# GpSimd waits, behind every second chunk's gathers, until that chunk's rows have landed

## What was changed

After it has issued the four gathers of chunk 1, 3 or 5 of a round, GpSimd waits on the chunk's own semaphore until all the rows of that chunk have landed, and only then goes on. Each of the three has a register of GpSimd's that counts by 64. Nothing else differs.

```diff
@@ -1209,6 +1209,9 @@
                                     kv[:, u * W + slot, :], None, kv_dram[l],
                                     bass.IndirectOffsetOnAxis(ap=idx[:, u, slot:slot + 1], axis=0),
                                     bounds_check=N - 1, oob_is_err=False).then_inc(kv_sem[c], 16)
+                            if c % 2:
+                                landed[c].wait()
+                                settle(pool)
                         for c in range(CPS):
                             if c == 0:
                                 gather(c)
@@ -1217,6 +1220,7 @@
                                 gather(c)
                             pool.nop()
 
+                    landed = {c: Passed(pool, kv_sem[c], LANDED) for c in range(1, CPS, 2)}
                     released = Passed(pool, s["outx" if l else "var1"])
                     blocks = Blocks(pool)
                     with pool.Fori(0, NB) as b:
```

## What the kernel has to compute

```python
# layers 0 and 1 (in layer 2: mod_k = K[src] + 0.2 * rel, 4 heads, no feed-forward)
k = (xn @ wk[l] + bk[l]).reshape(n, H, DH)
v = (xn @ wv[l] + bv[l]).reshape(n, H, DH)
scores = jnp.einsum('ehd,ehd->eh', q[dst], k[src]) * scale
m = jax.ops.segment_max(scores, dst, num_segments=n)
ex = jnp.exp(scores - m[dst])
z = jax.ops.segment_sum(ex, dst, num_segments=n)
attn = ex / z[dst]
agg = jax.ops.segment_sum(attn[:, :, None] * v[src], dst, num_segments=n)
...
h = h + (agg.reshape(n, TD) @ wo[l] + bo[l]) - bo[l] * 0
xn2 = _layernorm(h, ln2_g[l], ln2_b[l])
ffn = jax.nn.gelu(xn2 @ w1[l] + b1[l], approximate=False) @ w2[l] + b2[l]
```

## Baseline

| | before |
|---|---|
| time, median of 3 runs (lowest to highest) | 5122.44 us (5120.97 to 5128.49) |
| the profiled execution's own time | 5124.19 us |
| span of the profile | 5122.5 us |
| mean granted TensorE clock | 0.805 |
| busy: PE, VectorE, ScalarE, GpSimd | 73%, 73%, 36%, 61% of the span |
| gathers of K and V | 2616, in 654 chunks (218 a layer) |
| gathers run in the span | from 586 us to 5073 us |

### One profiled run, no edit

How to read it: one execution, slowest core, us unless ns; L and a number is a source line. 1 busy time by engine, 2 the same in 40 slices (tenths; PEclk the granted TensorE clock), 3 DMA queues, 4 the chain that set the end, 5 groups by cost and what they waited for, 6 DMA issues and landing times. The chain is left out here.

```text
span 5122.5 us, 98945 instructions
## 1 busy us (share of the span) xinstructions
PE 3738.8 (73%) x17128; PEld 2821.3 (55%) x17129; DVE 3723.0 (73%) x6299; ACT 1851.6 (36%) x4006; POOL 3121.5 (61%) x3165
## 2 busy tenths in 40 slices
PE   8865467888888898277777888887466666666665
PEld 6432245666666666256666666665344555555544
DVE  6623377777777775577777777774699999888876
ACT  3532122333344445023333443444233333333333
POOL 0151367777777763577777776662677777666653
PEclk9877678888999999688888888898666666766666
DMA  3442666766666663566666665562566655555542
GB/s 117 170 134 84 152 172 192 205 196 188 198 205 189 186 197 110 167 183 206 204 196 189 212 202 183 175 186 86 149 178 191 181 174 165 164 165 149 144 134 73
DMA packets 370070, 864.59 MB, mean 169 GB/s; under 512 B 146801, under 2 KB 159559, under 8 KB 370006
## 3 DMA queue, kind: packets, MB, share of 16 engines
q0 software_dynamic: 246192, 731.47, 48.7%
q1 hardware_dynamic: 123496, 131.61, 8.0%
q10 hardware_dynamic: 318, 0.84, 0.0%
HBM read 791.84 MB, written 143.30 MB: 183 GB/s over the span
## 5 line engine op out<-in xcount | busy, mean ns | idle before, releaser
L1208 POOL DMA_INDIRECT kv<-kv_dram,idx x2616 | 2693.8, 1030 | 1151.4 <-issue 855.9
L1682 PE MATMUL ps_acc<-kv,ident 128*128 x5232 | 1283.3, 409 | 72.5 <-DVE kv L1353 71.9
L1682 PEld LDWEIGHTS ps_acc<-kv,ident 128*128 128x128 f32 x5232 | 1080.2, 208 | 271.8 <-issue 105.9
L1275 DVE TENSOR_TENSOR kv<-kv,ps_q 128x1024 f32 x654 | 786.0, 1214 | 236.3 <-DMA kv<-kv_dram,idx 120.5
L1280 DVE TENSOR_REDUCE sc<-kv 128x32 f32 (+2 forms) x654 | 785.1, 1211 | 32.6 <-issue 19.5
L1353 DVE TENSOR_TENSOR kv<-kv,ps_q x654 | 753.4, 1215 | 13.8 <-issue 0.2
L1733 PE MATMUL ps_big<-xnaT,w_ffn 128*128 128x128 f32 x3136 | 538.8, 352 | 118.4 <-ACT xnaT L1583 118.4
L1733 PEld LDWEIGHTS ps_big<-xnaT,w_ffn 128*128 128x128 f32 x3136 | 523.0, 265 | 148.2 <-issue 148.2
L1676 PE MATMUL ps_acc<-acc_scaled,ident 128*128 128x256 f32 x306 | 116.9, 469 | 357.4 <-DVE zrun L1345 357.4
L1578 ACT COPY acc<-rec_in 128x256 f32 (+1 forms) x98 | 39.7, 405 | 920.2 <-issue 863.1
L1746 PE MATMUL ps_w<-w_ffn,shared 128*128 128x256 f32 x1568 | 364.7, 386 | 0.0
(11 more groups left out here) (208 smaller groups left out, 5177.4 us busy)
## 6 DMA issues: line engine op xcount, KB each, us to landing
rec_dram<-rec_out POOLq DMA_DIRECT2D x98, 512.0 KB, 3.8
rec_in<-rec_dram SPq DMA_DIRECT2D x98, 512.0 KB, 5.2
kv<-kv_dram,idx POOLq DMA_INDIRECT x2616, 3.7
rec_by_node<-rec_in SPq DMA_DIRECT2D x49, 512.0 KB, 2.9
windows<-kv SPq DMA_DIRECT2D x49, 384.0 KB, 2.4
kv_dram<-rec_in SPq DMA_DIRECT2D x49, 256.0 KB, 2.1
rec_out<-in_x SPq DMA_DIRECT2D x48, 128.0 KB
w_ffn<-in_L_gnn_w SPq DMA_DIRECT2D x4, 1024.0 KB, 6.6
```

Source lines behind the costliest of these rows:

```text
L1208: pool.indirect_dma_start(kv[:, u * W + slot, :], None, kv_dram[l], bass.IndirectOffsetOnAxis(ap=idx[:, u, slot:slot + 1], axis=0), bounds ...
L1275: nc.vector.tensor_tensor(at, at, q, ALU.mult).then_inc(s["mul"], 1)
L1682: mm = nc.tensor.matmul(ps_acc[:, 0:D], ident[:], at[:, :, slot, :].rearrange("p a d -> p (a d)"), start=False, stop=False, skip_group_che ...
```

## A guess before measuring

The prediction took GpSimd's issue stream to bound layers 0 and 1, and VectorE layer 2. Added stalls of 205 + 175 + 75 = 455 us on 5122 us gave 5577 us, range 5430 to 5700 us.

## On the chip

The kernel now needs 18.1% more time.

| | before | after |
|---|---|---|
| time, median (lowest to highest) | 5122.52 us of 8 runs (5119.92 to 5128.82) | 6051.0 us of 8 runs (6047.28 to 6056.59) |
| ratio, 95% interval | | 1.181 (1.1797 to 1.1823) |
| span of the profile | 5122.5 us | 6047.3 us |
| mean granted TensorE clock | 0.805 | 0.756 |
| first gather of layer 0, of layer 1, of layer 2, last gather of all | 586, 2069, 3587, 5072 us | 583, 2428, 4268, 5997 us |

The kernel became 928 us slower. The last line comes from GpSimd's timeline; the three layers' gathers begin where it says, and not at the round numbers given ahead of the prediction. From layer to layer the change costs 362, 322 and 243 us, together the whole difference: what stands ahead of the gathers and behind them moved by 3 us at the most.

A forecast was written before the change was run, and what follows sets the result against it.

The forecast's parts named there:

- GpSimd's issues set the time in layers 0 and 1: Layers 0 and 1: GpSimd's issue stream is the limit or within a microsecond; 20 gathers fill 26 of 31.18 us.
- 97 waits a layer: Behind odd chunks of each block: 218 chunks a layer make about 97 waits, so 245 us a layer.
- About 2.4 us a wait, 2.5 with its semaphore: Behind each odd chunk: rows land 3.7 us after issue, the next gather would start after 1.3 us.
- The landing itself: Behind each odd chunk's last gather: its rows land 3.7 us after issue, at the median.
- 40 and 70 us hidden in layers 0 and 1, some 170 in layer 2: Stalls hidden in existing waits or slack: about 40 and 70 us; in layer 2 perhaps 75 of 245 us remain.
- The way to the other side: VectorE and TensorE's chain is the limit, GpSimd's lead swallows the stalls: about 5125 us; chance within 0.2% 0.03.

## Afterwards

### Why the prediction was wrong

The change makes GpSimd stop, behind every second chunk of four gathers, until that chunk's rows have landed. The prediction had the direction and the limit right: 5577 us were expected, with a range up to 5700 us, and 6051 us measured. What failed is the cost of a wait, from which one part was left out.

- **GpSimd's issues set the time in layers 0 and 1.** Right. GpSimd was busy for only 61% of the span, but it issued a gather every 1.30 us almost without a wait. With all the waits, 381 us of added idle time at the stops made layer 0's gathers, from the first to the last, 367 us longer. With the wait behind the first odd chunk alone, 50 of 97 a layer, the kernel took 5507.64 us: the loss goes with the number of stops.
- **97 waits a layer.** Right; the trace has 97.
- **About 2.4 us a wait, 2.5 with its semaphore.** This step failed. It took the 3.7 us from issue to landing, less the 1.30 us of the next gather, as if GpSimd could issue at the moment of landing, but for 0.1 us of the semaphore. The next gather starts 4.9 us after the last one, so a wait inside a round costs 3.6 us, and one at the end of a block 4.8 us. The difference is the work of GpSimd's sequencer between the landing and the next gather: 1.2 us inside a round and 3.3 us at the end of a block, by its own instructions in the trace. In a running stream it is done while gathers that were handed over earlier are being issued: in layer 0 of the kernel before, the sequencer's instruction for a gather stands 6.2 us ahead of the gather's start at the median, in the kernel after 3.1 us, and behind a stop 0.75 us. So 0.30 us is all that shows before; behind a wait that lets the engine run dry, the work stands in the open. With the landing wait replaced by a wait for a 0.2 us copy of GpSimd's own, each place inside a round still had 1.20 us of idle time, each end of a block 3.3 us, and the kernel took 5451.72 us. The price stood in the kernel before, where GpSimd waits for its own copy of the node numbers and the gather of the nodes' records follows after 1.19 us:

```profile
915.37 0.19 POOL L1196 COPY node_at<-node_rank  x1
916.75 1.02 POOL L1187 DMA_INDIRECT rec_in<-rec_by_node,node_at  x1 [1.19 <-issue]
```

- **The landing itself is the other part.** Right in kind, and in size inside a round: 3.7 us at the median, before and after. With 97 waits a layer for earlier rows instead (50 for the chunk before, 47 for still older ones), the kernel took 5137.51 us, 14 us over the 5123.86 us beside it. With the wait one gather further on (5447.4 us), the idle time per stop fell from 3.9 to 2.2 us.
- **40 and 70 us hidden in layers 0 and 1, some 170 in layer 2.** Too much for the first two: 14 and 49 us were. Layer 2, where VectorE is the limit and GpSimd had 205 us of waits ahead of a block's first gather, hid 153 us of them, and 11 us went to shorter instructions; the net cost there was 243 us and not 75, nearly all of it again by the dearer stops, which added 407 us and not 245.
- **The way to the other side**, that VectorE and TensorE set the time and GpSimd's lead swallows the stops, didn't come about: VectorE's waits for rows went from 120.5 to 1215.2 us.

The main cause of the measured 928 us, then: 97 times a layer GpSimd, whose stream of issues is the limit, stops for 3.6 to 5 us. Inside a round about 2.4 us of that is the rest of the gather's way to memory and back, and 1.2 us its sequencer's work up to the next gather. This made the three layers 362, 322 and 243 us longer. Layer 0 has 72 stops inside a round, which added 262 us, and 24 at the end of a block, which added 119 us: a mean of 4.0 us, or 385 us for 97. Had the term been 4.0 us and the rest stayed as forecast, the sum would have been about 3 x 145 us higher, or 6010 us.

The landing has a price on paper too. The Trainium skill, page "DMA: Bandwidth & Descriptors", section "Anatomy of one DMA — SWDGE (gpsimd) path", fits 2.0 us and bytes / 436e3 us to a DMA from GpSimd; for the 128 rows of 2 KB of a gather that makes an estimate of 2.6 us. The trace of the kernel after shows 2.1 at the least, 3.7 at the median and 5.7 at the most, and the measurement decides. The Trainium skill, page "Perfetto Trace Analysis", section "Sequencer Loop", has the sequencer read instructions and push them into the engine's queue, while control instructions are executed by the sequencer itself. The trace agrees: the branch, the register step and the waits between two gathers are instructions of the sequencer, and the engine's 0.30 us gaps do not show them as long as the sequencer is ahead.

TensorE's granted clock fell from 0.805 to 0.756 of full speed, and the matmuls of the feed-forward part went from 352 to 367 ns. By layers it was 0.87, 0.86 and 0.68 before and 0.79, 0.80 and 0.66 after, where TensorE had more idle time. That is an effect and not the cause: GpSimd's idle times alone add up to the longer layers.

### What to carry to other kernels

A blocking wait on the engine that issues the DMAs costs the whole way of the last transfer and, behind it, the sequencer's work up to the next one, less the time of what the engine still has to do. Price it by an existing row in which that engine waits for something that has just ended (here 1.19 us), and price it apart at the end of a loop body (here 3.3 us). An issue stream with 0.30 us gaps at 61% busy can be the limit: look at the gaps and not at the share. If such a wait is needed, set it on transfers that were issued a few steps earlier: with the waits on the chunk before, four gathers or 5.2 us back, or on older rows, as many waits cost 14 us instead of 928. Where such a wait still holds the sequencer, the gathers handed over before it keep the engine busy.

### What was not expected of the hardware

The stops at the end of a block have both parts in other sizes. With all the waits, in the 24 of layer 0, the rows of the block's last gather land after 2.1 us at the median and 2.5 us in the mean, against 3.7 us inside a round, and the next instruction follows 3.27 us (mean) after the landing, against 1.2 us. With GpSimd's wait for its own copy of 0.2 us in place of the wait for the rows, the same place has 3.27 us too, and the inside of a round 1.22 us against 1.21 us in the mean: what follows a met wait takes the same time, whatever was waited for. Why the last gather of a block lands sooner was not tried and stays open; a block's last slots are those that the fewest of its nodes have, which would fit, but no run here shows it.
